# Moving three copies in an attention and feed-forward kernel: the output group's eviction from VectorE to ScalarE, the kept residual from ScalarE to GpSimd, and two wider copies in place of four

## What was changed

The eviction `o_group<-o_ps` goes from VectorE to ScalarE at the same steps, behind the pair of exponentials and ahead of ScalarE's other work of the step, with the same waits. The copy `x_kept<-x_mid` goes from ScalarE's step 20 to GpSimd, behind the inverse deviation of the same iteration and ahead of the addition that overwrites `x_mid`. The high parts of the last layer's input, `hid_b<-acts`, are made in two ScalarE instructions of 1024 columns, at steps 44 and 46, in place of four of 512 at 44, 45, 46 and 48. GpSimd waits for them by counts to match.

```diff
@@ -578,6 +578,13 @@
                 src = fill_ps[0:rows, bank_of(name), :]
                 nc.scalar.activation(dst, src, ACT.Identity, **kw).then_inc(emptied["act"], 1)
 
+            def empty_o(j, g):
+                if not valid(j):
+                    return
+                act.wait_ge(pv_done, 16 * j + 4 * g + 4)
+                wait(act, o_moved, 64 * (4 * j + g))
+                nc.scalar.activation(o_group[:], o_ps[:], ACT.Identity).then_inc(o_emptied, 1)
+
             def gelu(last):
                 act.wait_ge(emptied["act"], last)
                 for half in (slice(0, 2), slice(2, 4)):
@@ -607,6 +614,10 @@
                 if u == 3 and valid(b - 3):
                     wait(act, x2T_split, min(b - 1, B) if isinstance(b, int) else b - 1)
                     empty(b, "w3", ffn_out[:], scale=s3[:, 0:1])
+                if u == 4:
+                    empty_o(b - 1, 3)
+                if u in (21, 37, 53):
+                    empty_o(b, (u - 20) // 16)
                 if u == 7 and valid(b - 2):
                     empty_h2(b, 0)
                 if u == 8 and valid(b + 1):
@@ -623,11 +634,6 @@
                     empty(b, "proj", proj_out[:], bias=proj_bias[:, 0:1])
                 if u in (11, 19, 29) and valid(b - 2):
                     empty_h2(b, {11: 1, 19: 2, 29: 3}[u])
-                if u == 20 and valid(b - 2):
-
-                    wait(act, x_mid_done, b - 1)
-                    wait(act, out_added, b - 2)
-                    nc.scalar.activation(x_kept[:], x_mid[:], ACT.Identity).then_inc(x_mid_kept, 1)
                 if u == 24 and valid(b + 1):
                     wait(act, q_split_done, b + 2)
                     empty(b, "k", turned[:], bias=qk_bias[:, 1:2])
@@ -648,11 +654,11 @@
                     act.wait_ge(emptied["act"], fill_count(b, f"gate{o}", "act"))
                     act.wait_ge(emptied["dve"], fill_count(b, f"up{o}", "dve"))
                     nc.scalar.activation(pre[:, o, :], pre[:, o, :], ACT.Tanh, scale=0.5).then_inc(tanh_done, 1)
-                if u in (44, 45, 46, 48) and valid(b - 2):
-                    k = min(u - 44, 3)
-                    if k % 2 == 0:
-                        wait(act, gelu_done, 4 * (b - 2) + 3 + k // 2)
-                    nc.scalar.activation(hid_b[:, 0, k, :], acts[:, k, :], ACT.Identity).then_inc(last_hi_done, 1)
+                if u in (44, 46) and valid(b - 2):
+                    half = (u - 44) // 2
+                    wait(act, gelu_done, 4 * (b - 2) + 3 + half)
+                    nc.scalar.activation(hid_b[:, 0, 2 * half:2 * half + 2, :], acts[:, 2 * half:2 * half + 2, :],
+                                         ACT.Identity).then_inc(last_hi_done, 1)
                 if u in (47, 51, 59, 63) and valid(b - 1):
                     o = (47, 51, 59, 63).index(u)
                     empty(b, f"h1_{o}", pre[:, o, :], scale=sh1[:, o:o + 1])
@@ -700,13 +706,6 @@
             def twice(a):
                 return a[:].rearrange("p (a n) -> p a n", a=1).broadcast_to([P, 2, N])
 
-            def empty_o(j, g):
-                if not valid(j):
-                    return
-                dve.wait_ge(pv_done, 16 * j + 4 * g + 4)
-                wait(dve, o_moved, 64 * (4 * j + g))
-                nc.vector.tensor_copy(o_group[:], o_ps[:]).then_inc(o_emptied, 1)
-
             def split_hi(dst, src, part):
                 nc.vector.tensor_copy(dst[:, 0, part, :], src[:, part, :]).then_inc(hid_hi_done, 1)
 
@@ -732,10 +731,6 @@
                     dve.wait_ge(fill_done, fill_count(b, "w3T"))
                     wait(dve, out_stored, 16 * (b - 3))
                     nc.vector.tensor_copy(y_out[:], tokens_of_bank("w3T")).then_inc(emptied["dve"], 1)
-                if u == 4:
-                    empty_o(b - 1, 3)
-                if u in (21, 37, 53):
-                    empty_o(b, (u - 20) // 16)
                 if u == 7 and valid(b - 3):
                     dve.wait_ge(emptied["dve"], fill_count(b, "w3T", "dve"))
                     take_stats(LN_OUT, y_out)
@@ -919,6 +914,10 @@
                     pool_ops.tensor_tensor(y_out[:], y_out[:], x_kept[:], ALU.add).then_inc(out_added, 1)
                 if valid(b - 1):
                     inverse_deviation(LN_POST, b - 1)
+                if valid(b - 2):
+                    wait_apart(pool, (x_mid_done, b - 1), (out_added, b - 2))
+                    pool_ops.tensor_copy(x_kept[:], x_mid[:]).then_inc(x_mid_kept, 1)
+                if valid(b - 1):
                     pool.wait_ge(normed[LN_POST], 4 * b)
                     pool.wait_ge(x_res_loaded, 16 * b)
                     wait(pool, x_mid_kept, b - 1)
@@ -938,7 +937,7 @@
                 place_v(b + 1, 1)
                 if valid(b - 2):
                     for half in (0, 1):
-                        pool.wait_ge(last_hi_done, 4 * (b - 2) + 2 * half + 2)
+                        pool.wait_ge(last_hi_done, 2 * (b - 2) + half + 1)
                         split_hidden(hid_b, acts, slice(2 * half, 2 * half + 2)).then_inc(last_lo_done, 1)
                 place_v(b + 1, 2)
                 if valid(b + 2):
```

## The computation

```python
def attn(x, qkv_w, qkv_b, proj_w, proj_b):
    q, k, v = moveaxis((x @ qkv_w + qkv_b).reshape(b, n, 3, 16, 8), 2, 0)
    attn = softmax(einsum('bnhd,bmhd->bhnm', q, k) * 8 ** -0.5)
    return einsum('bhnm,bmhd->bnhd', attn, v).reshape(b, n, c) @ proj_w + proj_b

def ffn(x, ...):                       # lin(x, w, s) = (x @ w.T) * s, w in {-1, 0, 1}
    h = silu(lin(x, w1, s1)) * lin(x, w2, s2)
    h = gelu(lin(h, h1, sh1)); h = gelu(lin(h, h2, sh2))
    return lin(h, w3, s3)

x = x + layernorm(attn(layernorm(x)))
return x + layernorm(ffn(layernorm(x)))
```

## The kernel as it stood

| | |
|---|---|
| median of 3 runs | 1505.39 us (1500.95 to 1509.3) |
| profiled execution | 1503.74 us, span 1501.9 us |
| TensorE / VectorE / ScalarE / GpSimd busy | 93% / 76% / 66% / 33% |
| the same in 800 to 888 us, one iteration | 84.76 / 72.22 / 64.17 / 31.55 us of 88 |
| granted TensorE clock in 250 to 1400 us | 0.99 |
| `o_group<-o_ps`, VectorE, 64 in all | 0.680 us each |
| `x_kept<-x_mid`, ScalarE, 16 in all | 0.632 us each |
| `hid_b<-acts`, ScalarE, 128x512, 64 in all | 0.632 us each |
| `y_out<-y_out,x_kept` add, GpSimd, 128x512 | 1.275 us each |
| GpSimd idle ahead of the `x_mid` additions, 250 to 1400 us | 24.2 us over 13 |

### One profiled run, no edit

One profiled execution on the slowest core, in us unless ns is written; L12 is line 12 of the kernel. 1 busy time (PEld: TensorE's weight loads), 2 busy tenths in 40 slices (PEclk: granted clock), 3 DMA queues, 4 the chain that ended last, 5 costly groups with the idle time before them and its releaser, 6 DMA issues. The chain is left out here.

```text
span 1501.9 us, 25494 instructions
## 1 busy us (share of the span) xinstructions
PE 1397.6 (93%) x7474; PEld 711.6 (47%) x7474; DVE 1136.5 (76%) x1967; ACT 985.7 (66%) x1654; POOL 489.5 (33%) x617
## 2 busy tenths in 40 slices
PE   7999999999999999999999999999999999999774
PEld 4444444544445454444445454444545444444453
DVE  4868778787978788787978878797878868784431
ACT  0655667677676767777677767767776767767332
POOL 2112224233333423333433423433342333332223
PEclk9999999999999999999999999999999999999988
DMA  5020202112120312112020211212031211200000
GB/s 133 16 54 15 57 17 50 24 40 37 32 39 14 60 18 48 30 36 37 17 53 15 57 22 41 34 35 34 14 60 18 50 29 30 39 21 12 11 0 14
DMA packets 54325, 51.17 MB, mean 34 GB/s; under 512 B 10232, under 2 KB 36216, under 8 KB 54264
## 3 DMA queue, kind: packets, MB, share of 16 engines
q1 hardware_dynamic: 54272, 50.50, 17.7%
HBM read 11.61 MB, written 4.19 MB: 11 GB/s over the span
## 5 line engine op out<-in xcount | busy, mean ns | idle before, releaser
L830 DVE TENSOR_REDUCE maxes<-s_ps 128x2 f32<-128x1024 f32 x506 | 615.2, 1216 | 215.4 <-PE s_ps L539 214.8
L669 ACT ACTIVATE probs<-sT_ps 128x512 f32<-128x512 f32 x1024 | 555.7, 597 | 313.9 <-PE sT_ps L520 312.1
L520 PE MATMUL sT_ps<-q_rows,k_rows 26*128 26x512 f32 x1024 | 277.8, 499 | 10.6 <-ACT probs L669 8.8
L552 PE MATMUL o_ps<-probs,v_cols 128*16 128x512 f32 x2048 | 274.3, 608 | 6.1 <-DVE o_group L708 6.0
L539 PE MATMUL s_ps<-k_rows,q_rows 24*128 24x512 f32 x1012 | 255.1, 500 | 14.6 <-DVE maxes L830 9.9
L520 PEld LDWEIGHTS sT_ps<-q_rows,k_rows 26*128 26x128 f32 x1024 | 103.5, 183 | 334.1 <-issue 201.2
L420 PE MATMUL fill_ps<-hid_a,h1T 128*128 128x512 f32 x768 | 227.1, 422 | 22.7 <-DVE hid_a L714 14.3
L420 PE MATMUL fill_ps<-hid_a,h2T 128*128 128x512 f32 x768 | 229.4, 417 | 4.9 <-ACT pre L579 4.7
L420 PEld LDWEIGHTS fill_ps<-hid_a,h1T 128*128 128x128 f32 x768 | 133.3, 191 | 85.7 <-issue 33.0
L420 PEld LDWEIGHTS fill_ps<-hid_a,h2T 128*128 128x128 f32 x768 | 132.7, 190 | 51.0 <-issue 21.6
L579 ACT ACTIVATE pre<-fill_ps,sh 128x512 f32<-128x512 f32 x128 | 88.0, 688 | 96.5 <-PE fill_ps L420 95.1
(11 more groups left out here) (102 smaller groups left out, 1653.7 us busy)
## 6 DMA issues: line engine op xcount, KB each, us to landing
q_rows<-q_split SPq DMA_DIRECT2D x256, 48.0 KB
k_rows<-k_split SPq DMA_DIRECT2D x256, 48.0 KB
o_chan<-o_group SPq DMA_DIRECT2D x256, 32.0 KB
x_in<-in_L_attn_x SPq DMA_DIRECT2D x16, 256.0 KB, 2.9
x_res<-in_L_attn_x SPq DMA_DIRECT2D x16, 256.0 KB, 3.3
out_x<-y_out SPq DMA_DIRECT2D x16, 256.0 KB, 3.2
q_rows<-max_rows SPq DMA_DIRECT2D x128, 8.0 KB
gated<-in_L_ffn_h_w SPq DMA_DIRECT2D x1, 1024.0 KB, 8.2
```

What stands on the lines that cost most here:

```text
L520: nc.tensor.matmul(sT_ps[:, sT_bank(u), :], k_rows[strip, g, P * kt:P * kt + P], q_rows[strip, g, :], start=True, stop=True).then_inc(sT_d ...
L552: last = nc.tensor.matmul(o_ps[32 * i:32 * i + 2 * D, :], v_cols[:, kt, 4 * g + i, :], probs[:, t % 2, i, :], start=(kt == 0), stop=(kt == 3))
L669: nc.scalar.activation(probs[:, t % 2, i, :], sT_ps[:, sT_bank(u), :], ACT.Exp, scale=SCALE).then_inc(exp_done, 1)
L830: nc.vector.reduce_max(maxes[:, g % 2, qt, i:i + 2], banks, AX.X).then_inc(max_done, 1)
```

## Forecast, written ahead of the run

TensorE, busy 84.76 of 88 us an iteration, sets the pace, so only its idle spots can be won back. Terms of 0.8 and 0.3 less 0.2 us were taken as about 0.8 us in 16 iterations, 13 us: 1492 us (1483 to 1506).

## On the chip

The kernel now needs 0.53% less time.

The changed kernel took 1496.93 us (median of 20 runs, 1490.09 to 1501.15) against 1503.94 us for the kernel before (20 runs). The two medians are 7.0 us apart. The ratio on record, which here is that of the means (1496.13 and 1504.08 us), is 0.9947, with a 95% interval of 0.9934 to 0.996: about 8 us, or 0.53%, less. The interval reaches to both sides of a gain of 0.5%.

A forecast was written before the change was run, and what follows sets the result against it.

The forecast's parts named there:

- less 0.2 us: TensorE: new, small waits take back 0.2 us an iteration of what the change gains.
- the main term: Behind step 37: TensorE's 0.72 us wait for the low part goes nearly away, worth 0.8 us an iteration.
- a term of 0.3: TensorE's waits for gating, maxima and eviction shrink a little, together 0.3 us an iteration.
- GpSimd's copy: Ahead of the x_mid addition: the copy, estimated at 1 to 1.3 us, falls into GpSimd's 1.9 us wait.
- the wait for the last low part goes away: After step 37: VectorE starts its maximum 0.4 us sooner, has 0.7 us less later; gain 0.8 us an iteration.
- ScalarE had the room: ScalarE bears four 0.63 us evictions, as it waits 1.5 us an iteration for gating; hardly waits for the DMA.
- The strongest way to slower: Step 37's eviction, with its DMA wait, delays the next exponentials 0.6 us in each of 16 iterations, making 1515 us.

## Looking back

### Why the prediction was right, and which step of it was wrong

The prediction was 1492 us (1483 to 1506) and faster by over 0.5% with a chance of 0.64. Measured were 1496.93 us against 1503.94, a ratio of 0.9947 (0.9934 to 0.996). The direction and the range held; of the forecast 13 us, 7 to 8 came, and whether the gain is over 0.5% the interval leaves open. (The terms of its sum, 0.8 and 0.3 less 0.2 us an iteration, make 0.9 and not the 0.8 that it went on with.) That the number came this near is in part luck: the main term, 0.8 us behind step 37, brought 0.31, the place that brought 0.52 had only a share of a term of 0.3, and GpSimd's copy, which cost 0.26, was set at nothing.

**The main cause.** Evicting the output group at step 21 on ScalarE shortens the path: TensorE had waited 0.31 us for VectorE's eviction there, and VectorE's maximum, maxima split and normalisations behind it had run 0.5 us later than they could. With that one eviction moved, and nothing else, the kernel took 1495.67 us, a ratio of 0.9948 (0.993 to 0.9966), and an iteration at full clock fell from 85.50 to 84.98 us. At equal granted clock (by one straight line of time against clock through the 87 runs of all the kernels, with an offset for each kernel) its runs are 7.3 us (± 0.8) below those of the kernel before. The prediction gave its main term to another place and only a share of 0.3 us to this one.

**The step that failed: the wait for the last low part goes away.** The prediction held that VectorE, freed of the eviction at step 37, would start its next maximum 0.4 us sooner and besides have 0.7 us less to do before the low part that TensorE waits for at step 47, worth 0.8 us an iteration. The first half is right (0.33 us sooner), the second counts the eviction twice: it lay ahead of the maximum, in the time that VectorE now spends waiting for the scores (an idle stretch of 1.22 us that ends with TensorE's product). From the maximum on, VectorE's unbroken row of maxima, gating and splits is as long as before (11.92 us to the start of the low part before, 11.94 after, in every iteration at full clock), and TensorE waits for it at several points on the way, so both move up together and the wait of 0.72 us at step 47 stays. In 250 to 1400 us that wait is 11.5 us before and after. With the eviction at step 37 alone moved, an iteration at full clock gained 0.31 us, and the kernel took 1502.83 us, a ratio of 0.9976 (0.995 to 1.0003); at equal granted clock its runs are 4.7 us (± 0.8) below those of the kernel before.

**The cost that was missed: GpSimd's copy is not free.** The prediction looked only at whether it fits into GpSimd's own wait of 1.9 us, where it does, at 0.61 us rather than the 1 to 1.3 estimated. But it runs at the moment when VectorE normalises. The four normalisations took 1.38 us in place of 1.11, and about 0.3 us of the 0.55 gained at step 21 were lost at the next maximum. With the kept residual put back on ScalarE they took 1.11 us again and an iteration fell from 84.92 to 84.66 us, although ScalarE then had both copies in one place; at equal granted clock that kernel's runs are 3.5 us (± 0.9) below the changed kernel's. With the evictions left on VectorE and only the kept residual and the high parts changed (below: the two copies alone), GpSimd's copy met the split of the maxima instead (0.33 us in place of 0.17) and the kernel was slower than before: 1510.55 us, a ratio of 1.0054 (1.0032 to 1.0075), of which 2.0 us (± 0.9) remain at equal clock. The Trainium skill, in "SBUF — State Buffer", section "Who interferes with whom", says that VectorE's copies, casts and tensor-scalar operations can take a port pair that GpSimd shares, and that whichever starts first holds it for its whole instruction. The trace agrees: GpSimd's copy starts 0.08 us ahead of the first normalisation, which takes 0.61 us in place of 0.34 and ends 0.08 us behind the copy; the second begins as the copy ends, 0.53 us behind the first in place of 0.26. By that section `tensor_reduce` never contends here, and with the two copies alone, where GpSimd's copy starts beside a maximum, that maximum does stay at 1.215 us.

**ScalarE had the room.** The prediction held that ScalarE could bear the evictions and would hardly wait for the DMA that frees their buffer. This held. The evictions on ScalarE waited 0.3 us in all for that DMA between 250 and 1400 us, and TensorE's wait for exponentials grew only from 5.9 to 6.4 us. It had one price: standing ahead of the gate's eviction, it held up the next gate product, 0.39 us at steps 38 to 40, which VectorE's row then hid (0.70 us gained at steps 42 to 44, 0.31 net). The strongest way to slower that was named, an eviction at step 37 that holds up the next exponentials by 0.6 us each time, therefore did not come.

**The wider high parts gave nothing that shows.** With the kept residual back on ScalarE, and so with all four evictions and the wide high parts, an iteration at full clock is 0.84 us shorter than before, and the evictions at steps 21 and 37, measured one by one, make 0.52 + 0.31 = 0.83 us. They ended a wait of GpSimd (30.1 us before, none after, between 250 and 1400 us) that no one waited behind.

**What stays open.** At full clock the changed kernel gains 0.58 us in each steady iteration, 9 us if all 16 gained it; 7 to 8 us were measured, and 6.6 us (± 0.7) at equal granted clock. Not all 16 do gain: with the eviction at step 37 alone moved, iteration 14, at full clock in both profiles, took 84.88 us against 84.70 before. The clock blurs whole times by more than the finer parts are worth: stretches at half clock came in 2 of 10 iterations in the profile before, in 3 after, in 5 with the kept residual on ScalarE and in 5 with the two copies alone. So as the times stand, the kernel with the kept residual on ScalarE (0.9941, 0.9917 to 0.9966) is not told from the changed one (0.9947), though the trace and the comparison at equal clock do tell them apart. The two copies alone lose 7 to 8 us where the trace accounts for 3 at full clock; their runs had a granted clock of 0.971 (median) against 0.977, and at equal clock the loss is 2.0 us (± 0.9). So the clock carries the rest, but what brings the stretches on was not tried.

### What to carry to other kernels

When an instruction is taken off an engine whose work sets the pace, ask what the next instruction on that engine waits for: the gain is how much sooner the next one can start, and not that plus the length of what was taken out. A wait further down the same unbroken row stays as it is when its waiting engine is tied to the row in between. Before work goes to an idle GpSimd, look at which VectorE instructions run beside it in that moment, because a copy that costs GpSimd nothing can stretch them on the path.

### What the runs showed of the hardware that was not expected

- A GpSimd copy of 128x512 float32 took 0.61 us by the profile, as short as ScalarE's (0.63 us) and half of a GpSimd addition of that size (1.275 us).
- It can hold up even a VectorE tensor-scalar instruction on 16 columns: 0.33 us in place of 0.17 with the evictions left on VectorE.
- TensorE's clock fell to half in stretches that, in iterations 4 to 13 of the changed kernel's profile and of that of the kernel with the two copies alone, began around steps 23 or 47, both behind the places where TensorE waits most (busy 2.43 of 3.40 us ahead of one at step 23). One stretch of 3.4 us made its iteration 1.1 to 1.5 us longer (profiles before and after), and 6.8 us at half clock in one iteration 2.3 to 3.0 us, several times the 0.3 to 0.5 us that one part of the change is worth.
